# Global attention and two local layers in one block: one merged reciprocal-root chain on GpSimd, the middle norm on ScalarE, and new engine orders

**Trace summary.** One profiled execution on the slowest core, in us unless ns is written; L12 is line 12 of the kernel. 1 busy time (PEld: TensorE's weight loads), 2 busy tenths in 40 slices (PEclk: granted clock), 3 DMA queues, 4 the chain that ended last, 5 costly groups with the idle time before them and its releaser, 6 DMA issues. The chain is left out here.

```text
span 3515.6 us, 77939 instructions
## 1 busy us (share of the span) xinstructions
PE 3131.3 (89%) x25728; PEld 2208.3 (63%) x25728; DVE 2616.9 (74%) x4896; ACT 2358.1 (67%) x6102; POOL 1661.9 (47%) x2200
## 2 busy tenths in 40 slices
PE   7999999999999999999994788888888888888885
PEld 4666656666666666666662567666667666667664
DVE  5777777777777777777774688888888888888873
ACT  5666666666666666666662676777777777777773
POOL 2344434444444344444443655555555555555551
PEclk9999999999999999999996899999999999999997
DMA  3000000000000000000001111111111111111111
GB/s 86 1 10 10 4 8 10 10 9 3 11 10 10 2 10 11 10 1 7 7 7 47 32 31 31 31 33 33 33 32 25 38 43 42 45 43 32 42 42 29
DMA packets 118965, 81.30 MB, mean 23 GB/s; under 512 B 79346, under 2 KB 108060, under 8 KB 116636
## 3 DMA queue, kind: packets, MB, share of 16 engines
q1 hardware_dynamic: 118684, 77.80, 9.2%
HBM read 19.08 MB, written 8.39 MB: 8 GB/s over the span
## 5 line engine op out<-in xcount | busy, mean ns | idle before, releaser
L538 POOL TENSOR_SCALAR probs<-probs,rec 128x512 f32<-128x512 f32 x1024 | 695.3, 692 | 969.9 <-DVE rec L370 952.7
L491 ACT ACTIVATE probs<-bank,negmax 128x512 f32<-128x512 f32 x1024 | 693.2, 684 | 318.5 <-DVE negmax L365 296.5
L365 DVE TENSOR_REDUCE negmax<-bank 128x2 f32<-128x1024 f32 x512 | 623.2, 1217 | 370.4 <-PE bank L246 370.4
L255 PEld LDWEIGHTS bank<-ident,probs 128*128 128x128 f32 x4096 | 452.0, 141 | 224.5 <-issue 165.5
L255 PE MATMUL bank<-ident,probs 128*128 128x128 f32 x4096 | 573.3, 278 | 10.6 <-issue 8.6
L1571 POOL TENSOR_TENSOR rot<-rot,rot_sin 128x1024 f32<-128x1024 f32 x128 | 304.3, 2378 | 435.3 <-DVE rot_sin L1359 435.2
L273 PE MATMUL bank<-probsT,v 128*64 128x512 f32 x2048 | 496.8, 606 | 0.9 <-DVE x_sum L395 0.9
L1213 ACT ACTIVATE probs<-bank,negmax,q_norm 128x128 f32<-128x128 f32 x1024 | 454.5, 476 | 63.6 <-DVE negmax L1401 56.8
L246 PE MATMUL bank<-kT,qT 64*128 64x512 f32 x3072 | 464.4, 419 | 1.8 <-DVE kT L360 1.4
L485 ACT ACTIVATE probsT<-bank 128x512 f32<-128x512 f32 x512 | 305.7, 597 | 224.9 <-PE bank L255 224.8
L246 PEld LDWEIGHTS bank<-kT,qT 64*128 64x128 f32 x3072 | 266.9, 185 | 228.7 <-issue 117.8
(11 more groups left out here) (114 smaller groups left out, 5637.8 us busy)
## 6 DMA issues: line engine op xcount, KB each, us to landing
v_mix<-v SPq DMA_DIRECT2D x32, 512.0 KB, 4.6
v_mix<-v SPq DMA_DIRECT2D x32, 384.0 KB, 5.9
x_slot<-in_L_attn_x SPq DMA_DIRECT2D x16, 256.0 KB, 3.0
work<-in_L_attn_x SPq DMA_DIRECT2D x8, 512.0 KB, 7.4
work<-x_sum SPq DMA_DIRECT2D x16, 256.0 KB, 2.3
resid<-x_base SPq DMA_DIRECT2D x16, 256.0 KB, 2.1
x_slot<-work SPq DMA_DIRECT2D x32, 128.0 KB
h_in<-x_mid SPq DMA_DIRECT2D x32, 128.0 KB
```

The source lines that it names most:

```text
L255: last = nc.tensor.transpose(bank[:, 4 + h, k * P:(k + 1) * P], probs[:, t, h, k * P:(k + 1) * P], ident[:, :])
L365: nc.vector.tensor_reduce(negmax[:, t, :], bank[:, 2 * (t % 2):2 * (t % 2) + 2, :], AX_X, ALU.max, negate=True).then_inc(max_ready, 1)
L491: last = nc.scalar.activation(probs[:, t, h, :], bank[:, 2 * (t % 2) + h, :], ACT.Exp, bias=negmax[:, t, h:h + 1], accum_out=sums[:, t, h: ...
L538: nc.gpsimd.tensor_scalar(probs[:, t, h, :], probs[:, t, h, :], rec[:, t, h:h + 1], 1.0, ALU.mult, ALU.mult).then_inc(normed, 1)
```

**Old kernel.**

| quantity | value |
|---|---|
| time, median of 3 (lowest to highest) | 3523.85 us (3522.55 to 3526.09) |
| profiled execution: time, span | 3517.41 us, 3515.6 us |
| TensorE busy | 3131.3 us (89%) |
| VectorE busy | 2616.9 us (74%) |
| ScalarE busy | 2358.1 us (67%) |
| GpSimd busy | 1661.9 us (47%) |
| mean granted TensorE clock | 0.963 |

**Reference program.**

```python
x = layernorm(x + (x + attention16heads(x)))           # 16 heads of 64, full 512x512 scores
def layer(x):                                          # twice: l = 0, 1
    h = shift_token(x)                                 # upper half of the channels from the token before
    q, k, v = split(h @ wqkv)                          # 8 heads of 64
    q, k = l2norm(q) * qs, l2norm(k) * ksc             # per head and token
    q, k = rotary_xpos(q, k)
    x = x + local_attention(q, k, v, window=64) @ wo
    h = shift_token(x)
    h = (h - mean(h)) / sqrt(var(h) + 1e-5) * lg + lb
    a, g = split(h @ w1 + b1)                          # 341 + 341
    return x + (a * gelu(g)) @ w2 + b2
x = layernorm(x + layer(layer(x)))
```

**Modification.**

- The two blocks become one, so that an engine goes from global attention to the local layers without a common stop. Tensors and semaphores that both halves use are allocated outside (`kept`). During the first 16 steps of global attention the first local layer's weights, tables, mask and biases are loaded, scaled and split, and sequence 0's tokens are loaded shifted before sequence 15 is normed.
- `deviations` moves to GpSimd and does the roots of q, k, the middle norm and the last norm in one chain of 72 columns. Its last refinement is a higher-order one, so two turns replace three.
- q is scaled like k in `to_unit`, on 1024 columns instead of 512; `keep_q_norm` and `scale_max` go away, and the exponential has no scale.
- The middle norm is four ScalarE activations instead of four VectorE operations. `ln_g` is multiplied into the up weights when they are split, and `ln_b` is multiplied with them into `b1` by 12 thin matmuls during global attention; `scale_normed` goes away.
- `x_mid` is held as two halves of channels, so that its shift moves longer pieces; the base is added into `work` in place; the last norm writes to `out_slot`.
- All five engine orders of a local step are new, and so is the placement in PSUM. The SyncE order is `mix_v` first; the feed-forward part of a sequence comes one step later.

```diff
 def global_attention(...)
+        def fold(n, l):                     # TensorE
+            for part in range(2):
+                for c in range(3):
+                    last = nc.tensor.matmul(bank[0:CHUNK, PROJ, 3 * part + c:3 * part + c + 1], w1_in[:, part, c * CHUNK:(c + 1) * CHUNK],
+                                            ln_l[:, l, 1:2], start=True, stop=True)
+        for b in range(NB - 4, NB - 1):     # SyncE
             store_norm(b, b)
-        sp.wait_ge(ln_done, 16 * NB)
-        sp.wait_ge(base_stored, 16 * NB)
+        wait_apart(sp, slot_ready, 2, passed_sp)
+        wait_apart(sp, ln_done, 16 * (NB - 1), passed_sp)
+        shift_tokens(sp, x_slot_l, work[:, 0:TILES, :], kept["x_loaded"])
+        store_norm(NB - 1, NB - 1)
 def local_layers(...)
-    block = ctx.enter_context(nc.Block())
         def step(s, l):                     # SyncE
+            mix_v(at(s, 3))
+            store_out(at(s, 7), layer_at(s, 7, l))
+            shift_mid(at(s, 4))
+            load_resid(at(s, 3), layer_at(s, 3, l))
             load_x(at(s, 0))
-            store_out(at(s, 4), layer_at(s, 4, l))
-            load_resid(at(s, 2), layer_at(s, 2, l))
-            shift_mid(at(s, 2))
-            mix_v(at(s, 1))
@@ turn_q
-            pe.wait_ge(rope_added, 4 * n + t + 1)
+            pe.wait_ge(unit, 4 * n + t + 1)
@@ exponent
-                                                bias=negmax[:, j % 2, h, m:m + 1], scale=q_norm[:, m, 2 * j + h:2 * j + h + 1],
+                                                bias=negmax[:, j % 2, u:u + 1],
@@ ScalarE
+        def norm_mid(n):
+            act.wait_ge(chain, LINKS * (n + 3))
+            for t in range(TILES):
+                last = nc.scalar.activation(h2[:, t, :].rearrange("p (h d) -> p h d", h=2), h2_in[:, :, t, :], ACT.Identity,
+                                            bias=shift[:, t:t + 1], scale=rnorm[:, NORMS + t:NORMS + t + 1])
-        def scale_normed(n, l):
-            nc.scalar.activation(h2T[:, :], bank[:, H3_AT, :], ACT.Identity, bias=ln_l[:, l, 1:2], scale=ln_l[:, l, 0:1])
@@ VectorE
-        def keep_q_norm(n):
-            nc.vector.tensor_copy(q_norm[:, :, :], rnorm[:, :, 0:LHEADS]).then_inc(q_norm_ready, 1)
-        def scale_max(n, j):
-            nc.vector.tensor_tensor(negmax[:, j % 2, :, :], rawmax[:, j % 2, :, :],
-                                    q_norm[:, :, 2 * j:2 * j + 2].rearrange("p m h -> p h m"), ALU.mult).then_inc(max_ready, 1)
-        def norm_mid(n):
-            for t in range(TILES):
-                last = nc.vector.tensor_scalar(h2[:, t, :], h2_in[:, t, :], mv[:, t, 0:1], rstd[:, t:t + 1], ALU.subtract, ALU.mult)
-        def deviations(n, l):
-            link(nc.vector.tensor_scalar(var[:, lo:hi], mv[:, lo:hi, 1], LN_EPS, None, ALU.add))
-            fast_rsqrt(nc.vector, link, rstd[:, lo:hi], var[:, lo:hi], tmp[:, lo:hi])
@@ GpSimd
-        def norms(n):
-            link(nc.gpsimd.tensor_scalar(sumsq[:, :], sumsq[:, :], NORM_FLOOR, None, ALU.max))
-            rsqrt(nc.gpsimd, link, rnorm[:, :, :].rearrange("p t h -> p (t h)"), sumsq[:, :], rtmp[:, :])
+        def deviations(n, l):
+            # x: sums of squares and variances, y: roots, s and t: scratch; each instruction waits for the one before
+            nc.gpsimd.tensor_scalar(y.bitcast(I32), x.bitcast(I32), -0.5, RSQRT_SEED, ALU.mult, ALU.add).then_inc(chain, 1)
+            for turn in range(2):
+                nc.gpsimd.tensor_tensor(s, y, y, ALU.mult).then_inc(chain, 1)
+                nc.gpsimd.tensor_tensor(s, s, x, ALU.mult).then_inc(chain, 1)
+                if turn == 0:
+                    nc.gpsimd.tensor_scalar(t, s, -0.5, 1.5, ALU.mult, ALU.add).then_inc(chain, 1)
+                    nc.gpsimd.tensor_tensor(y, y, t, ALU.mult).then_inc(chain, 1)
+            nc.gpsimd.tensor_scalar(t, s, 0.375, -1.25, ALU.mult, ALU.add).then_inc(chain, 1)
+            nc.gpsimd.tensor_tensor(t, t, s, ALU.mult).then_inc(chain, 1)
+            nc.gpsimd.tensor_scalar(t, t, 1.0, 1.875, ALU.mult, ALU.add).then_inc(chain, 1)
+            nc.gpsimd.tensor_tensor(y, y, t, ALU.mult).then_inc(chain, 1)
@@ to_unit
-            u = rot[:, t, INNER:2 * INNER].rearrange("p (h d) -> p h d", d=DH)
+            u = rot[:, t, :].rearrange("p (h d) -> p h d", d=DH)
         def step(s, l):                     # GpSimd
-            normalise(at(s, 2), 2)
-            normalise(at(s, 2), 3)
-            norms(at(s, 1))
-            to_unit(at(s, 1), 0)
-            to_unit(at(s, 1), 1)
-            to_unit(at(s, 1), 2)
-            to_unit(at(s, 1), 3)
             add_rotation(at(s, 0), 0)
+            add_rotation(at(s, 0), 1)
             add_base(at(s, 3), layer_at(s, 3, l))
-            add_rotation(at(s, 0), 1)
+            add_rotation(at(s, 0), 2)
             normalise(at(s, 1), 0)
-            add_rotation(at(s, 0), 2)
             normalise(at(s, 1), 1)
             add_rotation(at(s, 0), 3)
+            normalise(at(s, 1), 2)
+            normalise(at(s, 1), 3)
+            deviations(at(s, 0, LSTEPS + 4), layer_at(s, 0, l))
+            to_unit(at(s, 0), 0)
+            to_unit(at(s, 0), 1)
+            to_unit(at(s, 0), 2)
+            to_unit(at(s, 0), 3)
```

More of the change, by code:

```diff
@@ L76, in window_mask, with halves, by_tile, shift_halves @@
     return mask.reshape(P, SEQ)
-def global_attention(nc, ctx, bank, resid, work, ident, x, w_q, w_k, w_v, w_o, b2, identity):
+def halves(flat):
+    return flat.rearrange("p (h t d) -> p h t d", h=2, t=TILES)
+def by_tile(split):
+    return split.rearrange("p h t d -> p t h d")
+def shift_halves(sp, to, source, done):
+    sp.dma_start(to[:, 0, :, :], source[:, 0, :, :]).then_inc(done, 16)
+    sp.dma_start(to[1:P, 1, :, :], source[0:P - 1, 1, :, :]).then_inc(done, 16)
+    sp.dma_start(to[0:1, 1, 1:TILES, :], source[P - 1:P, 1, 0:TILES - 1, :]).then_inc(done, 16)
+def shift_tokens(sp, to, source, done):
+    half = P // 2
+    sp.dma_start(to[:, :, 0:half], source[:, :, 0:half]).then_inc(done, 16)
+    sp.dma_start(to[1:P, :, half:P], source[0:P - 1, :, half:P]).then_inc(done, 16)
+    sp.dma_start(to[0:1, 1:TILES, half:P], source[P - 1:P, 0:TILES - 1, half:P]).then_inc(done, 16)
+def global_attention(nc, block, ctx, sems, bank, resid, work, ident, kept, x, w_q, w_k, w_v, w_o, b2, identity,
+                     wqkv, w1, b1, ln_g, ln_b, q_scale, k_scale, tables, mask):
     def sb(name, shape, dt=F32):
@@ L85, in sem @@
     def sem(name):
-        return ctx.enter_context(nc.semaphore(name))
+        return sems.enter_context(nc.semaphore(name))
+    b2_last = sems.enter_context(nc.sbuf_tensor("b2_last", [P, P], F32))
+    stats = sems.enter_context(nc.sbuf_tensor("stats", [P, TILES, 6], F32))
+    mv = sems.enter_context(nc.sbuf_tensor("mv", [P, TILES, 2], F32))
+    var = sems.enter_context(nc.sbuf_tensor("var", [P, TILES], F32))
+    rstd = sems.enter_context(nc.sbuf_tensor("rstd", [P, TILES], F32))
+    tmp = sems.enter_context(nc.sbuf_tensor("tmp", [P, TILES], F32))
     wo_all = sb("wo_all", [P, PAIRS, P])
@@ L101, in global_attention @@
     zT = sb("zT", [P, SEQ])
[L102 to L109, removed]
+    table0 = sb("table0", [P, TILES, 2, 2, DH])
+    qk_scale = sb("qk_scale", [P, LAYERS, 2, 2, DH])
+    mask0 = sb("mask0", [P, SEQ])
+    x_sum = kept["late"][:, 0:2 * SEQ].rearrange("p (u c) -> p u c", u=2)
+    x_base = kept["late"][:, 2 * SEQ:3 * SEQ]
+    wqkv_in, wqkv_parts, w1_in, w1_parts = kept["wqkv_in"], kept["wqkv_parts"], kept["w1_in"], kept["w1_parts"]
+    table, mask_b, ident_b, x_slot_l = kept["table"], kept["mask_b"], kept["ident_b"], kept["x_slot"]
     const_loaded = sem("const_loaded")
@@ L161, in _, with load_feed, load_local @@
         sp.dma_start(b2_last[:, :], b2[LAYERS - 1].partition_broadcast(P)).then_inc(b2_loaded, 16)
+        def load_feed(l):
+            for part in range(2):
+                sp.dma_start(w1_in[:, part, 0:HID], w1[l, :, part * HID:(part + 1) * HID]).then_inc(kept["feed_in"], 16)
+        def load_local():
+            sp.dma_start(wqkv_in[:, :], wqkv[0]).then_inc(kept["attn_in"], 16)
+            sp.dma_start(table0[:, :, :, :, :].rearrange("p t a b d -> p t (a b d)"),
+                         tables.rearrange("(t p) a b d -> p t (a b d)", p=P)).then_inc(table_in, 16)
+            for l in range(LAYERS):
+                for i, w in enumerate((q_scale, k_scale)):
+                    sp.dma_start(qk_scale[:, l, 0, i, :], w[l].partition_broadcast(P)).then_inc(scale_in, 16)
+                    for half in range(2):
+                        sp.dma_start(qk_scale[:, l, 1, i, half * (DH // 2):(half + 1) * (DH // 2)],
+                                     w[l, (1 - half) * (DH // 2):(2 - half) * (DH // 2)].partition_broadcast(P)).then_inc(scale_in, 16)
+            sp.dma_start(mask0[:, :], mask).then_inc(mask_in, 16)
+            wait_apart(sp, pad_ready, 1, passed_sp)
+            wait_apart(sp, slot_ready, 1, passed_sp)
+            load_feed(0)
+            for l in range(LAYERS):
```

(161 more changed lines are left out.)

517 lines of the change are left out of this document (242 added, 275 removed).

**After the run.** The kernel now needs 4.3% less time.

The changed kernel takes 3374.86 us (median of 4, 3370.54 to 3376.83) against 3524.97 us for the kernel before beside it. The ratio is 0.9572, with a 95% interval of 0.9555 to 0.9589: 4.3% faster. The profiled execution has a span of 3375.0 us (first to last instruction; its timed duration is 3376.83 us).

A forecast was written before the change was run, and what follows sets the result against it. With TensorE's 40.2 us as floor, GpSimd's ring was taken to bound local steps, at 43.5 us. 3524 - 36 (handover) - 130 (steps) + 14 (end) = 3372, leaned up to 3385 us, range 3315 to 3465.

The forecast's parts named there:

- the local steps evenly at 43.5 us: Local half: each of 31 steps takes 43.5 us instead of 47.7, 4.2 us less, 130 us in all.
- Queue order and VectorE's roots form one ring, and moving them opens it.: Local step: x_mid's shift ahead of mix_v, TensorE's 4.37 us wait, VectorE's 7.0 us roots and 1.11 us norm close 47.7 us.
- GpSimd's ring (scores, exponentials, division, roots, scaling) closes at 42 to 44 us.: Local step after the change: scores wait for GpSimd's roots and scaling after the previous sequence's last division; estimated 42 to 44 us.
- The terms for GpSimd: GpSimd in a local step: root chain of about 7 us, scaling of q and k about 8 us.
- TensorE's work, named at 40.2 us: Local step: TensorE's busy time of 40.2 us was called the floor, with the step forecast above it at 43.5 us.
- 36 us from the handover.: Global attention to local layers: loading weights, tables and tokens early gains 36 us of TensorE's 41.9 us standstill.
- 14 us more at the end.: End of the kernel: the deeper pipeline costs about 14 us more.

**Why the prediction held in its total, and which of its steps did not.**

**The main cause.** A step is the time from one sequence's x_mid to the next. The change made the kernel 4.3% faster (3374.9 against 3525.0 us) because in layer 0 of the local half TensorE stopped waiting: a step fell from 47.8 to 40.2 us, of which TensorE is busy 39.3 us, and the 16 intervals that cover this layer gave 116 us of the 141 us between the two profiled spans. About 0.9 of the 7.6 us is TensorE's own work, which took 40.2 us a step at a granted clock of 0.93 before and takes 39.3 us at 1.00; the rest is waiting that went. Two waits had held it. One is the queue order. With the transfer mix_v put back behind the shift of x_mid on SyncE's queue, in the changed kernel with a second slot for the residual, whose steps otherwise take 40.2 us, they took 47.8 us, and TensorE waited 6.0 us in each for v_mix. The other is VectorE working beside GpSimd: on the kernel before, with mix_v moved ahead and the root chain shortened, steps took 45.3 us, and 42.5 us once the middle norm came before the wait for GpSimd's roots instead of behind it, out of GpSimd's scaling of k. The changed kernel has neither the roots nor that norm on VectorE. This second cause is shown on the kernel before only: nothing was put back on VectorE in the changed one. The last 2.3 us, from 42.5 to 40.2, were not split up further: the new orders of the other engines, the later feed-forward part and the scaling of q were not tried by themselves.

**The forecast was 3385 us, and the time fell inside its range (3315 to 3465), but it got there by errors that cancel.** It priced the local steps evenly at 43.5 us. In truth layer 0 runs at 40.2 and layer 1 at 49.4 us; from the first x_mid to the last, 31 intervals took 1349.4 us, 43.5 us on average. That the average meets the forecast is luck: neither layer runs at it, and neither was forecast by what limits it.

- *"Queue order and VectorE's roots form one ring, and moving them opens it."* Right for the queue, incomplete for VectorE. Moving mix_v alone on the kernel before gave 2.4 of the 4.4 us that TensorE waited for it (3447.6 us). Leaving six of the links out of VectorE's root chain, which made the stretch from the chain's first link to the norm 1.8 us shorter, gave 1.2 us a step (3475.8 us), and beside the moved mix_v next to nothing (3437.4 us, steps of 45.3 instead of 45.4 us). The part of VectorE that counted was the middle norm, whose 1.1 us became 3.8 us while GpSimd scaled k, and the wait for GpSimd's roots ahead of it.
- *"GpSimd's ring (scores, exponentials, division, roots, scaling) closes at 42 to 44 us."* Wrong. Layer 0 runs at 40.2 us, and in its steps, the first aside, GpSimd still waits 1.3 to 1.8 us for the middle norm's moments ahead of the chain. So this ring would close in 38.4 to 38.9 us. The terms for GpSimd were about right (chain 6.6 us, scaling 7.5 us, where about 7 and 8 were forecast). What was taken too long is the rest, from the scores over the exponentials to the last division: 27 to 29 us by the forecast, under 25 us by the trace. TensorE's work, named at 40.2 us and then set aside, is what binds: it is busy 97.7% of the time.
- *The prediction saw no new ring in layer 1.* This is the miss that costs time. SyncE's queue issues its DMAs in a fixed order, which puts the residual's load, which waits for GpSimd's addition of the sequence before, ahead of the next load of x, mix_v and the shift. The shift leaves 8.5 us after x_mid begins; VectorE, whose order is fixed too, waits 9.28 us for it, the next sequence's split and rotations come late, and so does GpSimd's next addition, which the residual waits for. With a second residual slot, so that this load waits one sequence less, layer 1 fell from 49.4 to 40.3 us a step and the kernel to 3254.4 us. The change as made thus left 120 us of its possible gain in this queue.
- *"36 us from the handover."* Measured from the start to the first x_mid it is 20.6 us. TensorE's gap of 41.9 us is gone, but global attention's last matmul comes 9.6 us later (at 1881.5 instead of 1871.9 us), and TensorE then waits 12.8 us for the second sequence's tokens, which the queue loads behind ten loads of weights and biases. The delay of global attention had reached 9.9 us by the 47th of its 128 steps. Of this, 3.4 us come in steps 7, 8, 13 and 14 (steps 7 and 13 hold the 12 thin matmuls that fold `ln_b` into the bias), and 2.3 and 2.1 us in steps 31 and 47, where the clock differs: TensorE was busy 15.9 us there instead of 14.3, at a granted clock of 0.91 instead of 1.00. Which of the added loads, splits and folds causes the rest, and why the clock fell there, was not tried.
- *"14 us more at the end."* The last x_mid to the end grew by only 1.9 us, and the two intervals before it shrank by 25.7 us, as the last steps have less work and no longer wait.

**TensorE's clock.** In layer 0 of the changed kernel TensorE is busy 97.7% and the granted clock reads 1.00; in layer 1, with waits of 5.2 and 2.7 us in each step, it reads 0.92 on average; with the second residual slot 1.00 in both. The average hides two levels. In a step of layer 1, behind a wait of 5.2 us for v_mix, the clock is 0.50 (1.2 GHz) for 4.1 us and then 1.00 (2.4 GHz) again, also behind the wait of 2.7 us that follows; in five of 13 such steps it falls a second time. With mix_v put back, the clock is 0.50 for 5.5 us behind the wait of 6.0 us, as in nearly every step of that kernel, and TensorE's own work in a step takes 41.3 instead of 39.1 us: of the 7.6 us that the step grew by, about 2.2 are the clock's.

**VectorE beside GpSimd.** The norm's four operations took 1.12 us when GpSimd's scaling ran after them and 3.78 us when it ran beside them, 0.95 us each, at the pace of GpSimd's operations of 1.01 us each. The Trainium skill, page "SBUF — State Buffer", section "SBUF: two separate sides", says that VectorE and GpSimd share a pair of ports, which a VectorE operation takes when it runs in a mode that uses two ports or has two inputs in SBUF, and that whichever engine starts first holds the pair for its whole instruction while the other blocks. By that rule each norm operation, if it runs in such a mode, would wait for one of GpSimd's to end; the traces agree, since the excess is 0.67 us on each, but no run here shows the mode. The same section says that ScalarE never waits for anyone; in the changed kernel, where the norm is on ScalarE and is issued while GpSimd's scaling of 7.5 us runs, its four operations take 1.64 us, and each of the 128 in the trace takes 0.48 to 0.50 us.

**What to carry to other kernels.**

A queue that issues its DMAs in a fixed order can be read like an engine: for each entry that waits, ask what waits behind it, and give a load its own slot before it holds up a transfer on the critical ring. When a change removes one ring, look in each part of the program for the next one by itself; an average step of 43.5 us hid one of 40.2 and one of 49.4. Small VectorE operations on SBUF tiles should not stand beside long GpSimd operations when another engine waits for them; changing the order of two lines was worth 2.9 us a step.

**What the runs showed of the hardware that was not expected.**

A token shift is three DMAs, and the third moves data of one partition only. Yet its issue holds the queue about 6.5 us when the two before it move half of the channels of each token, in pieces of 256 bytes (the load of x: 6.36 us in the timeline of the changed kernel, 6.34 at the least), and 1.1 us (median of 32) when they move whole kilobytes (x_mid in halves). The third DMA itself changed too, from three pieces of 256 bytes to one of 768. With the longer pieces the packets on the hardware queue fell from 118684 to 95036. That the queue must first take the pieces of the DMAs before is inferred from these durations, not shown.
